# All causal masks of the row maxima on VectorE, aggregated norm statistics, cell rounding on ScalarE, value moves on GpSimd, and products with values issued together

**Profile.** How to read it: one execution, slowest core, us unless ns; L and a number is a source line. 1 busy time by engine, 2 the same in 40 slices (tenths; PEclk the granted TensorE clock), 3 DMA queues, 4 the chain that set the end, 5 groups by cost and what they waited for, 6 DMA issues and landing times.

```text
span 4615.0 us, 112499 instructions
## 1 busy us (share of the span) xinstructions
PE 4297.2 (93%) x31120; PEld 2782.0 (60%) x31120; DVE 3406.1 (74%) x9165; ACT 2494.3 (54%) x4963; POOL 1699.4 (37%) x3343
## 2 busy tenths in 40 slices
PE   4999999999999999997899999999999999999920
PEld 2666666666666666665466666666666666666520
DVE  6788888888888888873777777777777777777522
ACT  2555556655566555552455555555555565555511
POOL 2333333333333333332343443433443344343224
PEclk7999999999999999997899999999999999999965
DMA  3223222232232322321444444443443444443257
GB/s 90 73 73 86 70 80 79 71 85 72 78 84 67 83 76 74 85 65 55 124 115 116 113 119 114 120 120 109 118 118 109 118 119 110 114 119 109 66 189 270
DMA packets 358519, 468.10 MB, mean 101 GB/s; under 512 B 54305, under 2 KB 307233, under 8 KB 358433
## 3 DMA queue, kind: packets, MB, share of 16 engines
q1 hardware_dynamic: 358432, 467.07, 35.5%
HBM read 286.53 MB, written 178.26 MB: 101 GB/s over the span
## 4 chain that ended last, share of the span: by engine, by line
PE 91%; issue 4%; POOL 2%; DVE 2%; DMA 1%; ACT 0%; SPq 0%; POOLq 0%; DVEq 0%; ACTq 0%
PE ps_w L940 39%; PE ps_y L1035 15%; PE ps_max L1004 14%; PE ps_exp L1020 13%; PE ps_w L956 6%; PE ps_max L1008 3%; PE ps_w L1060 1%; POOL x_in L565 0%; POOL xn L565 0%; PE ps_w L989 0%; POOL x_res L565 0%; DVE wh L704 0%; DVE ps_max L776 0%; DVE wl L706 0%; ACT probs L632 0%
## 5 line engine op out<-in xcount | busy, mean ns | idle before, releaser
L513 POOL TENSOR_SCALAR_AFFINE_SELECT probs<-probs 128x128 f32<-128x128 f32 (+2 forms) x2816 | 1072.2, 387 | 2088.8 <-ACT probs L632 2055.0
L632 ACT ACTIVATE probs<-ps_exp 128x512 f32<-128x512 f32 (+1 forms) x2816 | 1468.6, 560 | 595.4 <-PE ps_exp L1020 478.1
L776 DVE CUSTOM_DVE_ANT_0 ps_max<-ps_max,neg_mask 128x512 f32<-128x512 f32 (+1 forms) x2048 | 1269.1, 633 | 409.1 <-PE ps_max L1004 400.9
L1004 PE MATMUL ps_max<-ks,qs 96*128 96x512 bf16 (+3 forms) x4096 | 1057.3, 307 | 36.8 <-DVE row_max L776 23.1
L1020 PE MATMUL ps_exp<-qs,ks 98*128 98x512 bf16 (+3 forms) x4096 | 927.5, 302 | 2.1 <-ACT probs L632 2.0
L1035 PE MATMUL ps_y<-probs,v_sb 128*32 128x512 f32 (+3 forms) x8192 | 765.4, 446 | 4.6 <-POOL probs L513 4.5
L1004 PEld LDWEIGHTS ps_max<-ks,qs 96*128 96x128 bf16 x4096 | 379.8, 98 | 564.2 <-issue 259.5
L768 DVE TENSOR_REDUCE row_max<-ps_max 128x2 f32<-128x512 f32 (+1 forms) x768 | 511.0, 686 | 249.5 <-PE ps_max L1008 248.9
L644 ACT ACTIVATE gate<-ps_w,col 128x512 f32<-128x512 f32 x384 | 264.4, 689 | 658.4 <-PE ps_w L940 658.4
L1020 PEld LDWEIGHTS ps_exp<-qs,ks 98*128 98x128 bf16 x4096 | 345.7, 98 | 314.3 <-issue 115.0
L940 PE MATMUL ps_w<-tT_h,wh 128*128 128x512 f32 x768 | 358.1, 466 | 3.3 <-DVE tT_l L759 3.3
(11 more groups left out here) (113 smaller groups left out, 7131.7 us busy)
## 6 DMA issues: line engine op xcount, KB each, us to landing
scratch<-parts SPq DMA_DIRECT2D x576, 128.0 KB
qs<-scratch SPq DMA_DIRECT2D x256, 192.0 KB, 3.1
qs<-scratch SPq DMA_DIRECT2D x256, 128.0 KB, 3.1
x_dram<-x_new SPq DMA_DIRECT2D x64, 512.0 KB, 4.5
ks<-scratch SPq DMA_DIRECT2D x128, 192.0 KB, 3.5
x_in<-x_dram SPq DMA_DIRECT2D x40, 512.0 KB, 6.2
x_res<-x_dram SPq DMA_DIRECT2D x40, 512.0 KB, 4.5
x_in<-x SPq DMA_DIRECT2D x32, 512.0 KB, 4.5
```

The lines of the kernel that those rows point to most:

```text
L513: pool.affine_select(out=pr, in_=pr, compare_op=ALU.is_ge, fill=0.0, base=0, pattern=[[0, k], [1, P]], channel_multiplier=-1).then_inc(S[" ...
L632: act.activation(probs[:, P_AT[u], 0:used], ps_exp[:, E_AT[u], 0:used], ACT.Exp)\
L776: dve.tensor_tensor_reduce(out=bank, in0=bank, in1=neg_mask[:, T - width:T], scale=1.0, scalar=LOWEST, op0=ALU.add, op1=ALU.max, accum_out ...
L1004: ins = pe.matmul(bank, qs[0:ROWS, 4 * g + j, qb * P:(qb + 1) * P], ks[0:ROWS, 4 * g if ph.shared else 4 * g + j, 0:width], start=True, st ...
```

**Timings so far.**

| | before |
|---|---|
| time, median of 3 (lowest, highest) | 4617.52 us (4615.95 to 4625.52) |
| profiled execution: time, span | 4616.72 us, 4615.0 us |
| TensorE matmul busy | 4297.2 us (93%) |
| VectorE busy | 3406.1 us (74%) |
| ScalarE busy | 2494.3 us (54%) |
| GpSimd busy | 1699.4 us (37%) |
| mean granted TensorE clock | 0.964 |
| mask products on TensorE (L1008) | x2048, 345.7 us busy |
| cell rounding on VectorE (L848) | x64, 63.7 us busy |
| value moves on VectorE (L807) | x128 of 128x256 and x128 of 128x64, 43.5 + 24.0 us busy |

**Task.**

```python
x = x + attn_a(layernorm(x))   # latent = x @ Wc_down; q = latent @ Wq_up; one shared k, v of 16 columns
x = x + cell(layernorm(x))
x = x + attn_b(layernorm(x))   # 16 heads of 16 columns, q, k, v each with its own weight
x = x + cell(layernorm(x))

# both attentions, for each of 16 heads
att = softmax(where(causal, q @ k.T * 0.25, -inf))
y = att @ v                    # then @ Wc_proj or @ Wo.T

# cell layer, c starts as in_c for every row
f = sigmoid(x_t @ wf.T + c @ uf.T + bf)
i = sigmoid(x_t @ wi.T + c @ ui.T + bi)
g = tanh(x_t @ wc.T + c @ uc.T + bc)
c = f * c + i * g
h = tanh(x @ wo.T + c_final @ uo.T + bo)
```

**Modification.**

- Units of several heads get no mask product; VectorE does one masked maximum for each head in them, as it did for units of one head.
- The norm's mean and variance come from `bn_aggr`, one for each of the 4 blocks of tokens, in place of 7 small operations; GpSimd adds the epsilon and takes the power.
- The high part of the cell state is rounded on ScalarE, with the factor 0.5 moved into the weights.
- The values are moved to the operand of the products on GpSimd in place of VectorE.
- The tables of all engines are new. On TensorE, parts of the products with the values that had other work between them stand together. Only the tables of TensorE are shown here.

```diff
 TABLES = {
     "A": {
-        "PE": {0: "p3.2 x", 1: "p3.3 x m1", 2: "x", 3: "y3", 4: "x x lat yT0 x x p0.0 yT1 x", 6: "q0",
-               7: "x o0", 9: "o1 kv x", 11: "x", 12: "p0.1 v0", 13: "p0.2", 15: "p0.3 x x", 16: "v1",
-               17: "p1.0 m2 sT0", 20: "x x sT1", 21: "p1.1 x q1 x p1.2 x p1.3", 22: "a0 g0 x a1 x x",
-               24: "g1 x x a2 g2 x x", 25: "a3 x", 26: "g3 x", 27: "a4 x x g4 x a5 m3 x", 28: "x g5 x",
-               29: "x p2.0 x", 30: "xT0", 32: "h0", 34: "x p2.1", 35: "p2.2 y0", 36: "x m0",
-               37: "p2.3 x h1 x x", 38: "y1", 39: "p3.0 x", 40: "x xT1", 42: "x y2 p3.1", 43: "x"},
...
+        "PE": {0: "lat x", 2: "p3.2 p3.3 x m1", 3: "x", 4: "y3", 5: "q0 x", 6: "x", 7: "yT0 p0.0 x yT1 x",
+               8: "kv x", 9: "x", 10: "o0 o1", 12: "x p0.1", 13: "v0 x", 15: "p0.2 p0.3 v1 x q1",
+               18: "p1.0 x x sT0 sT1", 20: "x p1.1 m2 x a0 x g0 x a1", 21: "x",
+               22: "x g1 x h0 x a2 x x g2 m3 x p1.2 p1.3", 23: "x x a3", 24: "x", 25: "x g3 a4 x x",
+               27: "g4 x", 28: "y0 x a5 g5 p2.0", 29: "m0", 31: "x", 32: "xT0 x", 33: "p2.1", 34: "xT1 x",
+               36: "x", 37: "p2.2 p2.3 x h1", 39: "x x p3.0", 40: "x", 41: "y1 x", 42: "y2 p3.1 x", 43: "x"},
...
     "B": {
-        "PE": {0: "x", 1: "p3.2 m1 p3.3", 2: "x", 3: "x", 4: "y3 x q0 x yT0", 7: "x x", 8: "k0 x yT1",
-               9: "x p0.0 x o0 o1 q1", 10: "p0.1 x", 12: "v0 x v1 p0.2 x sT0 sT1 p0.3 x x",
-               14: "k1 x a0 x x g0", 15: "x", 16: "a1", 17: "g1 x p1.0 x x", 19: "a2 m2 x", 20: "x g2 x",
-               21: "p1.1 x p1.2 x m3", 22: "p1.3", 24: "a3 g3 x", 25: "a4 x x g4 a5", 26: "x x g5 x h0",
-               27: "x y0", 29: "p2.0", 30: "xT0 x", 31: "m0", 32: "x", 33: "p2.1 x x", 34: "p2.2",
-               36: "x p2.3", 37: "x", 38: "h1 x p3.0", 39: "y1 x", 41: "y2 x", 42: "xT1 x", 43: "p3.1"},
...
+        "PE": {0: "q0 x", 1: "p3.2 p3.3 x m1", 2: "x", 3: "y3 x k0", 4: "x", 5: "yT0 x", 6: "yT1",
+               7: "x p0.0 x o0 o1 x x v0 q1", 8: "x x v1 k1 x", 9: "p0.1", 10: "x sT0 sT1", 11: "p0.2 p0.3 x",
+               13: "x a0", 14: "x x g0 x x a1 x", 15: "x g1", 16: "a2", 17: "x x", 18: "g2 a3", 19: "m2",
+               20: "x", 21: "g3 p1.0 p1.1 x m3 a4 x", 22: "g4 x y0 x", 24: "x", 25: "p1.2 p1.3", 26: "x x",
+               27: "a5", 29: "x", 30: "p2.0", 31: "x x g5", 32: "x", 34: "y1 x p2.1 p2.2 p2.3",
+               36: "m0 x x h0", 37: "x", 38: "xT0 h1", 40: "x", 41: "x p3.0 xT1 y2", 42: "x", 43: "p3.1 x"},
...
-            def rstd(ph, n, name, i):
-
-                wait(pool, ph, name, n, TB + 7)
-                pool.tensor_tensor(ln_t[i][:, 2, :], ln_t[i][:, 1, :], power[:, :], ALU.pow).then_inc(S[name], 1)
-
-            def item(ph, b, use):
+            def scales(ph, n, name, i):
+
+                summed = pool.to_reg(ph.val(name, n, 2 * TB))
+                pool.wait_ge(consts, CONSTS)
+                pool.wait_ge(S[name], summed)
+                pool.tensor_scalar(rstd[i][:, :], mean_var[i][:, :, 1], EPS, None, ALU.add).then_inc(S[name], 1)
+                wait(pool, ph, name, n, 2 * TB + 1)
+                pool.tensor_tensor(rstd[i][:, :], rstd[i][:, :], power[:, :], ALU.pow).then_inc(S[name], 1)
+
+            def move_values(ph, n, w, g):
+
+                if g == 0:
+                    for use in w.last_of_banks(OFF["v0"], ("v0", "v1")):
+                        count = pool.to_reg(w.count(use, OFF["v0"]))
+                        pool.wait_ge(consts, CONSTS)
+                        pool.wait_ge(work_free[w.slot(use, OFF["v0"])], count)
+                after = ph.val("pv_done", n, NQ * (g + 1) - NQ * GROUPS)
+                if not isinstance(after, int) or after > 0:
+                    after = pool.to_reg(after)
+                    pool.wait_ge(consts, CONSTS)
+                    pool.wait_ge(S["pv_done"], after)
+                heads = 1 if ph.shared else 4
+                src = v_next[:, :, 0:1, :] if ph.shared else v_next[:, :, 4 * g:4 * g + heads, :]
+                pool.tensor_copy(v_heads[g][:, :, 0:heads, 0:D], src).then_inc(S["v_moved"], 1)
...
+            def state_high(ph, n):
+
+                wait(act, ph, "c_sum", n, 6)
+                act.activation(c_h[:, :, :], cell[:, :, :], ACT.Copy).then_inc(S["c_new"], 1)
+
             def item(ph, b, w, use):
                 n = b + OFF[use]
-                if use[0:2] == "xT":
+                if use == "s0":
+                    state_high(ph, n)
...
+                scale = 0.5 if i in (U_F, U_I, U_G, U_O) else 1.0
+                dve.tensor_scalar(wh[:, at], raw[:, 0:used], scale, None, ALU.mult).then_inc(w_high, 1)
                 dve.wait_ge(w_high, i + 1)
-                dve.tensor_tensor(wl[:, at], raw[:, 0:used], wh[:, at].bitcast(F32), ALU.subtract).then_inc(w_low, 1)
-            dve.wait_ge(consts, 3 + GROUPS)
-            dve.tensor_copy(ident_b[:, :], ident[:, :]).then_inc(ident_cast, 1)
+                dve.scalar_tensor_tensor(out=wl[:, at], in0=raw[:, 0:used], scalar=scale, in1=wh[:, at].bitcast(F32),
+                                         op0=ALU.mult, op1=ALU.subtract).then_inc(w_low, 1)
...
-                dve.tensor_scalar(c_h[:, :, :], cell[:, :, :], 0.5, None, ALU.mult).then_inc(c_start, 1)
+                dve.tensor_copy(c_h[:, :, :], cell[:, :, :]).then_inc(c_start, 1)
                 dve.wait_ge(c_start, done + 4)
-                dve.scalar_tensor_tensor(out=c_l[:, :, :], in0=cell[:, :, :], scalar=0.5,
-                                         in1=c_h[:, :, :].bitcast(F32), op0=ALU.mult, op1=ALU.subtract)\
...
-                a, v, mean = ln_t[i][:, 0, :], ln_t[i][:, 1, :], ln_t[i][:, 3, :]
-                diff, m2 = ln_t[i][:, 4, :], ln_t[i][:, 5, :]
-                sums = stats[i]
-
-                wait(dve, ph, name, n, TB)
-                dve.tensor_tensor(mean, sums[:, :, 1], sums[:, :, 4], ALU.add).then_inc(S[name], 1)
-                dve.tensor_tensor(diff, sums[:, :, 1], sums[:, :, 4], ALU.subtract).then_inc(S[name], 1)
-                dve.tensor_tensor(m2, sums[:, :, 2], sums[:, :, 5], ALU.add).then_inc(S[name], 1)
-                wait(dve, ph, name, n, TB + 3)
-                dve.scalar_tensor_tensor(out=a, in0=diff, scalar=0.25, in1=diff, op0=ALU.mult, op1=ALU.mult)\
-                    .then_inc(S[name], 1)
-                dve.tensor_scalar(v, m2, 1.0 / C, EPS, ALU.mult, ALU.add).then_inc(S[name], 1)
-                dve.tensor_scalar(mean, mean, 0.5, None, ALU.mult).then_inc(S[name], 1)
-                wait(dve, ph, name, n, TB + 6)
-                dve.tensor_tensor(v, v, a, ALU.add).then_inc(S[name], 1)
+                summed = dve.to_reg(ph.val(name, n, TB))
+                dve.wait_ge(consts, CONSTS)
+                dve.wait_ge(S[name], summed)
+                for b in range(TB):
+                    dve.bn_aggr(mean_var[i][:, b, :], stats[i][:, b, :]).then_inc(S[name], 1)
 
             def norm_apply(ph, n, src, dst, i, name, first):
 
-                mean, y = ln_t[i][:, 3, :], ln_t[i][:, 2, :]
...
+                wait(dve, ph, name, n, 2 * TB + 2)
                 for b in range(first, first + 2):
-                    dve.tensor_scalar(dst[:, b, :], src[:, b, :], mean[:, b:b + 1], y[:, b:b + 1],
+                    dve.tensor_scalar(dst[:, b, :], src[:, b, :], mean_var[i][:, b, 0:1], rstd[i][:, b:b + 1],
                                       ALU.subtract, ALU.mult).then_inc(S[name], 1)
...
-                if k > 1:
-                    wait(dve, ph, "max_full", n, u + 1)
-                    dve.tensor_reduce(row_max[:, u // NU, heads[0]:heads[0] + k, qb],
-                                      ps_max[:, u % MAX_BANKS, 0:k * width].rearrange("p (h n) -> p h n", h=k),
-                                      AX.X, ALU.max).then_inc(S["max_taken"], 1)
-                    return
                 full = dve.to_reg(ph.val("max_full", n, u + 1))
-                dve.wait_ge(consts, 3 + GROUPS)
+                dve.wait_ge(consts, CONSTS)
                 dve.wait_ge(S["max_full"], full)
-                bank = ps_max[:, u % MAX_BANKS, 0:width]
-                dve.tensor_tensor_reduce(out=bank, in0=bank, in1=neg_mask[:, T - width:T], scale=1.0, scalar=LOWEST,
-                                         op0=ALU.add, op1=ALU.max,
-                                         accum_out=row_max[:, u // NU, heads[0], qb:qb + 1])\
-                    .then_inc(S["max_taken"], 1)
+                for i, j in enumerate(heads):
+                    bank = ps_max[:, u % MAX_BANKS, i * width:(i + 1) * width]
+                    ins = dve.tensor_tensor_reduce(out=bank, in0=bank, in1=neg_mask[:, T - width:T], scale=1.0, scalar=LOWEST,
+                                                   op0=ALU.add, op1=ALU.max,
+                                                   accum_out=row_max[:, u // NU, j, qb:qb + 1])
+                ins.then_inc(S["max_taken"], 1)
...
-            def move_values(ph, n, w, g):
-
```

(90 more changed lines are left out.)

2 lines of the change are left out of this document (removed), and 36 rows, old and new, of the table TABLES.

**After the run.** New time over old: 0.9615, so faster.

The kernel after takes 4442.16 us (median of 4; 4437.63 to 4444.07) against 4617.51 us: ratio 0.9615, 95% interval 0.9599 to 0.9632, or 175 us less.

The account below looks back on a forecast made before the run. TensorE was taken to bound the kernel, busy 1699.39 of 1700 us in steady pass A. 4617 - 145 (masks) - 42 (joints) + 15 (new waits) = 4445 us, in 4395 to 4520; faster by over 0.2%: 0.88.

Parts of the forecast that it names:

- three terms of the sum: Amounts set against 4617 us: 145 us off for mask products, 42 us off for joints, 15 us added for new waits.
- The masks: Removing 2048 mask products from TensorE saves 110 to 180 us over 64 steps; 145, the middle, was used.
- the upper half of the term's range: Score products of the maxima on TensorE come down to the exponent's price: 2.8 us per element, up to 180 us.
- The lower end: The mask products on TensorE alone are worth 1.7 us of a batch element, 110 us over 64 steps.
- The joints: Ten more joints of value products on TensorE, four in pass A and six in pass B, each hiding 0.13 us: 42 us.
- New waits and the rest of the new order: An allowance of 15 us for new waits, as TensorE would end last, but not by much.
- VectorE's price: Masked maxima add 8 us per element on VectorE; rounding and value moves take back 2 us, shorter norms about 1.
- the serial pricing: VectorE's masked maxima taken as wholly serial: +0.46 us for each of 8 units, +1.07 for each of 4.
- TensorE still ends last: VectorE goes from 52 to at most 57 us in an element of 61, so TensorE stays the last to end.
- The strongest way to slower: VectorE holds the maxima's two banks 1.76 us; TensorE waits about 4 us per step beyond savings; near 4700 us; slower: 0.08.

**Why the prediction was right, and in which steps it was not.**

The time (4442.16 us for 4445), its direction and its range held, but three terms of the sum were wrong in size, and that they made up for each other to within 3 us is luck.

**Main cause of the measured outcome: the mask products leave TensorE, which bounds the kernel.** With the masks of several heads put back on TensorE, the kernel after took 4561.23 us, 119 us more than 4442.16; with the products left out of the kernel before and nothing in their place it took 4503.39 instead of 4618.09 us, 115 less, 56 ns for each of 2048. The other 57 us hang on the new order and the work moved between engines; with the masks on VectorE and that work moved, the new order by itself is worth 75 us (4516.68 us with the old tables). TensorE was busy for 1699.39 of 1700 us in the steady part before and for 1593.38 of 1600 after.

**The masks were forecast at 145 us and gave 119.** The step that failed is the upper half of the term's range: that the score products of the maxima would come down to the price of the exponent's once no mask stands between them. They stayed apart (9.9 and 9.2 us an element in the chain of waits of pass A without mask products, 10.0 and 9.2 with them), in part because 8 of the one kind and 4 of the other come right behind products with values, where they take longer. The lower end, the share of the mask line alone, 1.7 us an element or 110 us, was right.

**The joints were forecast at 42 us and are worth 77 to 97.** A joint is a place where two parts of the products with values, which had other work between them, now stand together; an element of pass A has four more of them, one of pass B six. The 0.13 us that each saves at the end of a run of value products was right, but mis-sized as the whole: a score product of 512 columns takes 0.32 us behind value products and 0.22 elsewhere, and a joint saves this too. 0.24 us at 320 joints is 77 us. With the ten joints split again, the kernel took 4539.67 us, 97.5 more; of the 20 us beyond 77 a part is a new wait of 0.3 us an element in pass B, and the rest has no cause shown.

**New waits and the rest of the new order were forecast at 15 us; they take back 20 to 40.** The measured parts are 119 and 77 to 97 and the whole is 175. TensorE's idle time in steady stretches, 6.62 of 1600 us and 5.97 of 1700, is some 15 us of it over both passes; the rest was not pinned down.

**VectorE's price was forecast at up to 8 us an element, with 3 us taken back by the work moved off it.** It was 2.7 and 2.8: busy time rose from 3406.1 to 3581.5 us with the masks alone, and fell to 3400.6 in a kernel with the same masks in the same order, but with norms, rounding and value moves changed too. The step that failed is the serial pricing: maxima of 128 columns start 0.25 us apart, not 0.44, since a read of the accumulator runs beside the next maximum, and successive maxima overlap as well. So "TensorE still ends last" held with more room than forecast.

**The strongest way to slower came true where only the masks were moved, by another mechanism.** It was said that VectorE would hold the two banks so long that the time ends near 4700. With the masks on VectorE and nothing else changed the kernel took 4690.52 us. In pass B VectorE wasn't too slow: at the end of a round of the loop it stood idle for 2.09 and 1.52 us, waiting for nothing that the profile shows, while the queue of instructions moved 5 packets of 8 KB per round, one of them from the moment at which the first stop began. TensorE waited 3.26 us for it and then ran at a granted clock of 0.66 for the next 5 us. That this is the loading of a long loop body and not VectorE's load was shown by lengthening the body of a kernel of 4516.68 us with waits that are always met: 12 more gave 4517.55 us and no loads in the loop, 24 more gave 4621.85 us and 115 packets from 2500 to 4100 us.

**So the rest of the change mattered in a way that the prediction didn't have.** It priced rounding, moves and norms by their busy time. They also take some 20 instructions out of VectorE's body of pass B (334 with the masks alone, 314 in the same order with the rest of the change, 312 in the kernel after), and the shorter bodies were not loaded anew. In the old order they are worth 174 us (4690.52 to 4516.68), and without them the masks cost more than they gave. In the new order they are worth 125 us (4567.4 to 4442.16), and there the loads are the smaller part: the stop is there too, 2.15 us in a round, but TensorE waited only 1.1 us for it and kept its clock of 1.00. The rest goes with VectorE's time: in pass A, where no body is loaded anew, the old order gains 0.9 us an element from the moved work (63.5 to 62.5), and the new order 1.7 (62.9 to 61.2).

The Trainium skill, Runtime: NRT & Kernel Launch, Instruction fetch mechanics, says that a taken branch whose target isn't in the current window of two pages forces a fetch before execution goes on. By that rule the stop stands where the trace has it, directly behind the last item of the body. Its size of the window, 512 instructions for most engines, does not account for the lengths by itself: a body of 326 was kept, bodies of 334 and 338 were not, and 331 went either way in two kernels.

**What to carry to other kernels.**

Before work is moved onto an engine that runs a loop, count the instructions of its body, not only its busy time: waits count too, and the bodies that were loaded anew here stopped VectorE for 2.1 to 3.6 us in a round. An idle stretch at the loop's end, together with packets on the instruction queue within the loop, is its mark. It may be put down to "issue", or to an engine whose work had ended long before, so compare the releaser's end with the start. A dozen met waits more or less is a cheap test. What a stop costs depends on how long the bounding engine has to wait for it: 3.26 us left TensorE a granted clock of 0.66 over the next 5 us, 1.8 and 1.1 us left it at 1.00. And price a switch between kinds of products by the pieces on both sides of it, not by the pieces of one kind.

**What the runs showed that was not expected.**

- A VectorE loop body of 326 instructions in pass B showed no instruction loads in the loop, one of 338 showed 115 packets of 8 KB in 1600 us, at a price of 104 us over the kernel. In pass A a body of 331 was not loaded anew (5 packets in 1600 us).
- The place of the same body, moved by 60 instructions, changed the time by 83 us (4690.52 to 4607.2) and the stops per round from two (2.09 and 1.52 us) to one (2.16), with the loads as before (111 and 116 packets). Behind the shorter wait TensorE's granted clock stayed 1.00 over 5 us, where it had been 0.66.
- With as many loads (118 packets) the new order without the moved work lost 1.1 us in a round: the same stop of 2.15 us met a TensorE that still had work.
- A score product of 512 columns took 0.32 us behind value products and 0.22 elsewhere.
- Masked maxima with an accumulator read of 141 ns start 0.25 us apart at 128 columns: reads are hidden.
